# Last stage of a decoder layer: the constants move behind the second tile's rows, the sum of logarithms into the second turn

### What does this kernel compute?

```python
query = h @ Wq.T
router_scores = (query @ Wr.T) @ (aux_keys @ Wr.T).T / sqrt(48) + log_rel
top_scores, top_idx = top_k(router_scores, 8)
attn = query . aux_keys[top_idx] / sqrt(64) + log_rel[top_idx]
aux_out = (softmax(attn) @ aux_values[top_idx]) @ Wvd.T @ Wvu.T
log_var = log1p(var(h))                        # per row
norm_var = log_var / (mean(log_var) + 1e-6)    # mean over all rows
learned = gelu(h @ Wu1.T + bu1) @ Wu2.T + bu2
u = clip(norm_var * 0.5 + sigmoid(learned) * 2.5, 0, 5)
gate = sigmoid(gate_w1 * clip((u - 0.5) / 1.5, 0, 1) + gate_bias)
out = h + where(gate < 0.05, 0, gate) * aux_out   # then + x
```

### Which lines change?

ScalarE's `constants_of` goes from before the loop to turn 0, behind `copy_t(1)`, the copy of the second tile's turned rows. TensorE calls `total` in turn 1 instead of turn 0, behind the scores of tile 1. TensorE's first `scores` also waits for `sum_ready`, a semaphore of stage d. `mean_of` stays in turn 0 of VectorE's stream.

```diff
@@ -1873,6 +1873,7 @@
             pe.wait_ge(q_ready, t + 1)
             if t == 0:
                 pe.wait_ge(ffn.m_ready, 2)
+                pe.wait_ge(ffn.sum_ready, ITS * QT)
 
             wait(pe, rs_ready, t)
             nc.tensor.matmul(RA[:, :, :].rearrange("p a n -> p (a n)"), q[:, :],
@@ -1927,7 +1928,7 @@
                 rows_t(t + 1)
             if inside(t):
                 scores(t)
-            if t == 0:
+            if t == 1:
                 total()
             if inside(t - 1):
                 down(t - 1)
@@ -2027,7 +2028,6 @@
         ffn.value_copy(act)
         copy_t(0)
         normal(1)
-        constants_of()
         for t in range(NT + 2):
             if inside(t - 1):
                 tanh(t - 1)
@@ -2048,6 +2048,8 @@
                 square(t)
             if inside(t + 1):
                 copy_t(t + 1)
+            if t == 0:
+                constants_of()
             if inside(t - 1):
                 learned(t - 1)
             if t == 0:
```

### Where does the old version spend its time?

One profiled execution on the slowest core, in us unless ns is written; L12 is line 12 of the kernel. 1 busy time (PEld: TensorE's weight loads), 2 busy tenths in 40 slices (PEclk: granted clock), 3 DMA queues, 4 the chain that ended last, 5 costly groups with the idle time before them and its releaser, 6 DMA issues.

```text
span 2972.0 us, 56100 instructions
## 1 busy us (share of the span) xinstructions
PE 2891.8 (97%) x19962; PEld 2163.4 (73%) x19962; DVE 2296.5 (77%) x5356; ACT 2102.1 (71%) x4002; POOL 707.7 (24%) x990
## 2 busy tenths in 40 slices
PE   7999999999999999999999999999999999999998
PEld 6888788766666787777777777777777777777765
DVE  5355644399989456888889888889888898888756
ACT  2122221299999223899998999998999999999875
POOL 0022221133221001223232322323232322323112
PEclk9999999999999999999999999999999999999999
DMA  5335343477776696213121222313131221212051
GB/s 174 117 124 180 129 149 120 114 189 192 183 184 153 201 289 179 48 37 73 37 67 42 50 60 69 72 37 73 37 72 37 59 50 41 68 37 62 30 147 76
DMA packets 264819, 301.62 MB, mean 101 GB/s; under 512 B 25376, under 2 KB 177120, under 8 KB 264288
## 3 DMA queue, kind: packets, MB, share of 16 engines
q1 hardware_dynamic: 264544, 298.04, 37.0%
HBM read 205.70 MB, written 92.27 MB: 100 GB/s over the span
## 4 chain that ended last, share of the span: by engine, by line
PE 90%; DVE 5%; issue 2%; DMA 1%; ACT 1%; SPq 0%; POOL 0%; DVEq 0%; POOLq 0%
PE d_T L1322 23%; PE a_M L469 16%; PE d_SC L1305 15%; PE ffn_O L1344 13%; PE c_M L1077 6%; PE b_T L708 3%; PE b_SC L699 3%; PE b_O L720 3%; PE e_U L1862 2%; PE d_T L1358 2%; DVE b_prob L814 1%; PE ffn_O L1348 1%; PE d_T L1330 1%; PE e_RA L1878 1%; PE c_T L1066 1%
## 5 line engine op out<-in xcount | busy, mean ns | idle before, releaser
L1322 PE MATMUL d_T<-feed_ident,d_prob 128*128 128x128 f32 x6144 | 845.1, 273 | 1.8 <-ACT d_PT L1426 0.8
L1415 ACT ACTIVATE d_prob<-d_prob,dsmall_nmax 128x1608 f32<-128x1608 f32 x512 | 838.3, 1637 | 0.6 <-DVE dsmall_nmax L1483 0.6
L1322 PEld LDWEIGHTS d_T<-feed_ident,d_prob 128*128 128x128 f32 x6144 | 732.6, 141 | 64.0 <-issue 11.8
L1426 ACT ACTIVATE d_PT<-d_T 128x512 f32<-128x512 f32 x1024 | 600.6, 598 | 157.4 <-PE d_T L1322 156.6
L1483 DVE CUSTOM_DVE_ANT_0 d_prob<-d_SC,cross_mask 128x804 f32<-128x804 f32 x512 | 508.3, 993 | 156.6 <-PE d_SC L1305 156.1
L1483 DVE CUSTOM_DVE_ANT_0 d_prob<-d_SC,cross_mask,dsmall_nmax 128x804 f32<-128x804 f32 x512 | 535.5, 1046 | 0.1
L1344 PE MATMUL ffn_O<-d_PT,near_V 128*32 128x512 f32 x3072 | 408.8, 605 | 0.0
L769 ACT ACTIVATE b_prob<-b_prob,b_nmax 128x128 f32<-128x128 f32 (+3 forms) x512 | 284.2, 561 | 101.3 <-DVE b_nmax L814 98.7
L1494 DVE COPY d_PT<-d_T 128x512 f32<-128x512 f32 x512 | 351.1, 686 | 4.3 <-PE d_T L1322 4.2
L1305 PE MATMUL d_SC<-cross_K,feed_Q 128*128 128x402 f32 x1024 | 320.4, 394 | 4.2 <-DVE dsmall_nmax L1483 3.8
L1305 PE MATMUL d_SC<-cross_K,qs_Q 128*128 128x402 f32 x1024 | 320.1, 394 | 0.0
(11 more groups left out here) (210 smaller groups left out, 4586.1 us busy)
## 6 DMA issues: line engine op xcount, KB each, us to landing
cross_kraw<-in_ctxT SPq DMA_DIRECT2D x128, 201.0 KB, 3.9
a_wraw<-in_wqkvT SPq DMA_DIRECT2D x48, 512.0 KB, 6.7
qk_hi<-a_st_hi SPq DMA_DIRECT2D x64, 256.0 KB, 2.3
qk_lo<-a_st_lo SPq DMA_DIRECT2D x64, 256.0 KB, 2.5
a_x<-in_x SPq DMA_DIRECT2D x16, 512.0 KB, 4.4
v_dram<-a_vst SPq DMA_DIRECT2D x32, 256.0 KB, 2.3
feed_K<-qk_hi SPq DMA_DIRECT2D x32, 256.0 KB, 7.2
feed_K<-qk_lo SPq DMA_DIRECT2D x32, 256.0 KB, 7.3
```

The costliest lines, as they stand in the source:

```text
L1322: last = nc.tensor.transpose(T[:, b, c * P:(c + 1) * P], prob[:, n % RING, at + (4 * g + c) * P:at + (4 * g + c + 1) * P], ident[:, :])
L1415: nc.scalar.activation(prob[:, n % RING, :], prob[:, n % RING, :], ACT.Exp, bias=nmax[:, s, 1, n:n + 1], scale=-1.0, accum_out=rsum[:, s, ...
L1426: nc.scalar.activation(PT[:, qt % 2, 4 * g:4 * g + 4, j * P:(j + 1) * P], T[:, slot_of(use), :].rearrange("p (c t) -> p c t", t=P), ACT.Co ...
```

### How fast was the old version?

| what | value |
|---|---|
| time, median of 3 | 2977.94 us (2975.91 to 2982.55) |
| profiled execution | 2973.83 us, span 2972.0 us |
| mean granted TensorE clock | 0.994 |
| busy PE / DVE / ACT / POOL | 97% / 77% / 71% / 24% |
| first projection of stage e (`e_U`, tile 0) starts | 2822.93 us |
| ScalarE's `constants_of`, from its first copy to the end of its last step | 2826.19 to 2828.5 us, 1.28 us of it a table load |
| first `e_qsb` copy | 2829.66 us |
| one turn in the steady part (`e_qsb` to `e_qsb`) | 8.42 us |
| `e_y` on DVE; `e_sq` on ACT, in turn 1 | 0.42 us; 0.40 us |
| `e_T`, 8 products, in turn 0 and in turn 1 | 1.65 us; 1.04 us |
| granted clock, 2822.9 to 2827.5 | 1.00 |
| PE idle, 2827.5 to 2829.9 | 2.40 us |
| granted clock, 2829.9-2834.0, 2834.0-2836.8, 2836.8-2840.2 | 0.55, 0.50, 0.95 |

### What was predicted before the run?

The prediction took stage e as one chain through TensorE and ScalarE's copies, so early delays reach the end in full. Order of waits 3.0 us (0.7 us gain included) plus half clock 1.9 us made 4.9 us: 2982.8 us, range 2979.5 to 2986.0.

### Did it help?

Change in run time: +0.21%.

| | before | after |
|---|---|---|
| time, median of 20 | 2977.93 us (2974.07 to 2982.55) | 2984.66 us (2982.64 to 2987.28) |
| profiled execution, span | 2973.83, 2972.0 us | 2984.93, 2983.1 us |
| start of the first projection (`e_U`, tile 0) | 2822.93 us | 2826.95 us |
| from there to the end of the span | 149.07 us | 156.15 us |

The ratio of the times is 1.0021, 95% interval 1.0015 to 1.0028: 6.7 us slower. The two spans differ by 11.1 us, but 4.0 us of that lie ahead of the first projection, where both kernels run the same code; in the eight profiles of this study that start lies anywhere from 2822.93 to 2828.28 us. Each kernel was profiled once, so a stage length is one reading.

The account below looks back on a forecast made before the run.

Parts of the forecast that it names:

- likeliest case: Whole kernel: the same time, chance 0.67, with 2982.8 us expected.
- central estimate: Whole kernel: 4.9 us slower, 2982.8 us, 0.16% more.
- the two cases: Whole kernel: the same time, chance 0.67, or slower by over 0.2%, chance 0.30.
- The gain that was said not to last: ScalarE, turns 0 and 1: first e_qsb about 2 us sooner, of which 0.7 us survives the DMA wait.
- The stall: VectorE, turn 0: mean_of waits for total behind tile 1's scores; tile 2's projection starts 3.0 us later, gain included.
- The clock: TensorE, idle some 3.5 us before tile 2's projection: half clock adds 1.6 us there, 0.3 us in following transposes.
- The strongest other side: TensorE, tile 2's turn: half clock covers transposes (0.6 us) and scores (0.95 us) fully; 6.2 us, 2984.1 us; chance 0.30.

### Why was the prediction right, and where its sum was short?

The main cause of the slowdown: `total`, the product that sums the logarithms over the partitions, went to TensorE's turn 1, while `mean_of`, which waits for it, stayed in VectorE's turn 0. With `total` alone put back the kernel took 2977.46 us (ratio to the kernel before 0.9998, 0.9989 to 1.0007); with the constants put back and `total` left in turn 1, 2984.34 us (1.002, 1.0011 to 1.0029). The changed kernel took 2984.66 us against 2977.93 us. Of the 7.08 us that its last stage is longer, some 3.1 us are the stall of VectorE and some 4.0 us the half clock of TensorE (worked out below).

- **The range and the likeliest case.** 2982.8 us was predicted, 2979.5 to 2986.0, with a chance of 0.67 on the same time and of 0.30 on more than 0.2% slower. 2984.66 us lies in the range. The central estimate of 0.16% was short of the measured 0.21%, whose interval (0.15% to 0.28%) lies on both sides of the bound of 0.2%, so which of the two cases came true is open.

- **The gain that was said not to last: right.** The prediction let the first copy of a projection follow 2 us sooner (it came 2.1 us sooner, 4.61 against 6.73 us after the start of that projection) but allowed 0.7 us of it to survive, since ScalarE behind it waits for a DMA. In the trace the projection of tile 1 starts 3.98 us sooner than before (7.17 against 11.15 us after the first), partly because the clock stayed up and `total` no longer stands ahead of it. ScalarE, which copies the weights for the product up, waits 1.75 us for their DMA all the same, and its next `e_qsb` comes 16.64 us after the first projection, against 17.25 us: a gain of 0.6 us.

- **The stall: right in kind and in size.** The prediction said that VectorE would wait for `total`, then do the four steps of the mean and WUL, and hold ScalarE's square and the `e_hT` copy behind `e_y`, 3.0 us in all. The trace shows VectorE waiting 11.28 us and ScalarE 6.28 us. With the clock held up by ten products whose results nobody uses, and the order left as changed, the stage from the first projection to the end took 151.80 us against 149.07 us before: 2.73 us for the order of waits, or 3.1 us if the DMA ahead of ScalarE's weight copy had landed as late as in the changed kernel (the copy started 10.83 us after the first projection there, 11.19 us in the changed kernel). The Trainium skill, "PSUM — Partial Sum Buffer", Engine vs sequencer instructions, says that the queues of ScalarE, VectorE and GpSimd are strictly first in, first out; by that, an early `e_y` cannot pass a late `mean_of`, and the trace agrees: what `e_y` of tile 1 waits for was there at 2843.80, and it came at 2850.41, behind `mean_of` and WUL.

- **The clock: the term that was mis-sized.** The prediction gave it 1.9 us: the projection of tile 2 at half clock and a little of what follows. It came to 4.0 us: the stage took 156.15 us in the changed kernel and 151.80 us with the clock held up, 4.35 us less, of which the sooner DMA is 0.37 us. The projection's own part, 1.88 us (6.45 against 4.57), was close to the 1.6 us said. What was missed lay ahead of it. The prediction let the clock fall in an idle stretch of some 3.5 us right in front of the projection of tile 2; that stretch measured 2.69 us, and the clock was at 0.50 before it began. An idle stretch ahead of the weights of tile 0 stands nowhere in it; the only time it has for the projection of tile 1 is the half-clock one of the trace of before, 6.07 us. In the changed kernel that projection ran at full clock, 4.57 us, and ended early; TensorE stood idle for 3.91 us, because ScalarE still waited for its DMA, and the clock was at 0.50 by the weights. So the transposes (1.91 for 1.04 us), the scores (2.07 for 1.12 us) and `total` (0.58 us, 0.38 with the clock held up) ran slowly, all of them ahead of the very product that VectorE waited for. The strongest other side named in the prediction added transposes and scores, with prices near the measured ones (0.6 and 0.95 us against 0.87 and 0.95), but put them in the turn behind that projection, where they ran at full clock (1.04 and 1.12 us). That its 2984.1 us is so close to the measured time is in part luck.

- **The two parts are not independent.** From the 156.15 us of the changed kernel, moving `mean_of` behind the scores takes 3.97 us and leaves 152.18; holding the clock takes 4.35 us and leaves 151.80; both together leave 148.82 us. These profiles differ in when the DMA ahead of ScalarE's weight copy landed (the copy started 11.19, 10.92, 10.83 and 10.22 us after the first projection). Counted from the start of that copy to the end of the span, the four take 144.96, 141.26, 140.97 and 138.60 us: the stall is worth 2.37 to 3.70 us and the clock 2.66 to 3.99 us, depending on which is taken first. The kernel with both remedies took 2978.54 us (ratio 1.0, 0.9991 to 1.0009), so within 0.1% nothing of the loss is left.

- **The constants behind the second tile's rows cost nothing.** With `total` in turn 0 and the constants moved, the stage took 149.32 us against 149.07 us. They also bring nothing there: TensorE then waits 2.38 us for the logarithms, its projection of tile 1 runs mostly at half clock (7.50 us), and what the early copy had won is given back. That `scores` waits also for `sum_ready` was in all experiments and was not tried by itself; the kernel with `total` put back and the one with both remedies had it too, and no loss.

### What carries over to other kernels?

When a producer is moved a turn later, move the consumer that waits for it in another engine's stream as well, or look up what stands behind that consumer: here four steps of 0.16 to 0.23 us, on 16 columns at most, held a whole tile. Work moved out of the way of TensorE helps only as far as the next wait of the helping engine; here a projection that ended 5.5 us sooner (11.74 against 17.22 us after the start of the first), in front of a DMA wait that had not moved, left 3.9 us of idle TensorE, and the clock that falls in it is then paid on the path. Redraw the idle stretches with the new durations before pricing the clock; do not take slow products over from the old trace.

### What did the runs show of the hardware?

An idle stretch of 2.4 us did not settle the clock by itself. In the kernel before, 2.41 us of idle time were followed by transposes most of which ran at half clock (1.65 us for eight); in the kernel with the constants ahead of the loop and `total` in turn 1 a stretch of 2.39 us, in the same place, was followed by transposes at full clock (1.04 us). The first two lines are of the kernel before, the last two of the other:

```profile
2829.91 0.30 PE L1870 MATMUL e_QV<-feed_ident,e_qsb 128*64 128x128 f32 x1 [2.41 <-ACT e_qsb L1963]
2830.05 1.65 PE L1854 MATMUL e_T<-feed_ident,e_hn 128*128 128x128 f32 x8
...
2831.69 0.30 PE L1870 MATMUL e_QV<-feed_ident,e_qsb 128*64 128x128 f32 x1 [2.39 <-ACT e_qsb L1964]
2831.83 1.04 PE L1854 MATMUL e_T<-feed_ident,e_hn 128*128 128x128 f32 x8
```

There the clock fell after the next two short gaps (1.91 and 0.80 us), at the transposes of the next turn (1.92 us). The Trainium skill, "TensorE: Matmul & The Clock Gate", What's actually happening, calls the slow start, the time at half clock before the rise, variable from run to run for the same kernel. No run here shows that: what differs here is the fall of the clock, in two kernels that were profiled once each, and whether one kernel keeps its clock at such a gap in one run and loses it in the next is open.

Adding work made the stage shorter. Ten products of 128x320 in float32, whose results nobody used, 5.71 us of TensorE (3.39 and 2.32), kept the granted clock at 1.00 in gaps that would have been idle and took 4.0 us off the stage. Twelve in each gap took 13.24 us and gave all of it back (156.51 us, against 156.15 without any), so such a filling has to be shorter than the gap.
